# Four group buffers loaded three ahead, register loads moved a pair ahead, and row 1 begun inside the last pairs of the first experts

## The chip, the cores and the metric

One core of a Trainium2 chip runs the kernel. The metric is the time of one execution on the device in microseconds (us). One execution was also profiled; its trace gives all rows below. The engines are TensorE (PE; PEld are its weight loads, which overlap the matmuls), VectorE (DVE), ScalarE (ACT), GpSimd (POOL) and SyncE (SP), which only issues DMAs here.

## What is computed

Eight rows of 512 tokens with 128 features go through two layers. In layer 0 the normalised input goes through an attention with 16 heads, 16 memory keys each, a mix over heads before and after the softmax and only the top 8 scores kept, and beside it through a mixture of 8 experts of which every token uses 2:

```
xn = layernorm(x)
s  = talking_heads_attention(xn)                       # per row: 16 heads, top 8 of the scores
h  = silu((xn @ W1[e] + b1[e]) * (xn @ W3[e] + b3[e])) # for the token's 2 experts e of 8
g  = silu(sum_k p_k * (h @ W2[e_k] + b2[e_k]) @ Wf + bf)
x  = x + s * g
```

Layer 1 has another attention (over channels) and another mixture of experts with limited capacity, `x = x + s1 * silu(moe1)`.

## The kernel before, in words

After a set-up (to about 105 us) the kernel computes the attention of row 0 and, between its units, scatters all normalised tokens, sorted by expert, into the DRAM buffer `x0_slots` (line 691). Then comes the stage that the change is about: the experts of layer 0 for all rows at once. After it follow rows 1 to 7 of the attention, with layer 1's routing between them, then the second experts and the end.

The sorted tokens fill 72 tiles of 128 slots; each tile belongs to one expert, whose number stands in `tile_e` in SBUF. Four tiles are a *group* (`GROUPS0` = 18), two a *pair* (`DUOS0` = 36, index `d`). The order is written out by hand, each engine with its own list, joined by semaphores:

- SP loads group `q` from `x0_slots` (line 568) into `xg0[q % 2]`, once group `q - 2` has been turned (`xg0_turned`). In the same iteration it waits for the biased output of group `q - 4` and stores it (`store_y0`, line 562), and loads a row of `x` for layer 1 (line 576).
- PE, `turned0(q)` (recorded at line 1712): four transposes of the group into PSUM `tr`; ACT `high0` and DVE `low0` (lines 987, 1358) split them in a high and a low part.
- PE, `up0(d)` (line 1802): for each of the two tiles it reads the expert's number with a register load (`value_load`) and does three matmuls of 128x512 with that expert's W1 and W3.
- DVE, `hidden0(d)` (line 1366): adds the bias of the tile's expert, again with one register load per tile; POOL (line 879) multiplies the halves; ACT `tanh0` (993) and DVE `silu0` (1372) make the silu; PE `hh_turned0(d)` (1712), ACT `turned0(d)` (999) and PE `down0(d)` (1822) make the output in PSUM.
- ACT `y0_out(q)` (1005) copies a group's output to SBUF, once the store of group `q - 2` has landed; POOL `y0_bias(q)` (700) adds b2 with one register load per tile (the waiting time of its queue is at line 698).

PE's order in iteration `d` (lines 2030 to 2038) is `up0(d)`, in even iterations `turned0(d/2 + 1)`, then `hh_turned0(d - 2)` and `down0(d - 3)`. After the last pair PE waits for all copies (`y0_copied`), turns row 1 (`x_turned(1)`); ACT and DVE split it (1014, 1019, 1377); POOL, behind its last two biases, splits the folded key weights (`split_m`, 708 and 710) and copies the memory keys (`next_g`, 719); PE multiplies the keys (`keys`, 1870: three matmuls with split operands in rows 1 to 7, one in plain fp32 in row 0), ACT and DVE split them again, and the first scores (1841) begin. POOL enters row 1 only when the last stores have landed.

## Time and profile before

| | us |
|---|---|
| median of 3 runs (lowest, highest) | 1522.11 (1516.35, 1522.14) |
| the profiled execution | 1525.78 |
| its span in the trace | 1524.0 |
| PE busy / weight loads busy | 1395.9 (92%) / 1201.6 (79%) |
| DVE / ACT / POOL busy | 1102.7 (72%) / 809.9 (53%) / 888.6 (58%) |
| chain that ended last | PE 63%, DVE 13%, issue 8%, POOL 7%, ACT 3%, DMA 2% |

A share of the whole span is a mean over stages with different limits. "Issue" is time in which an engine waited for nothing that the profile shows; register loads have no record, so a wait for one looks like this. PEclk is the clock that was granted to TensorE as a share of full speed: 1.00 is 2.4 GHz, 0.50 is 1.2 GHz. Matmuls are pipelined, so the weight loads (PEld) show PE's holes better than the matmuls.

### The profile page before, as it was taken

What the parts mean: (1) busy time and instruction counts of PE and PEld (TensorE: products, weight loads), DVE (VectorE), ACT (ScalarE), POOL (GpSimd) and SP (SyncE); (2) the same over time, 40 slices, a digit from 0 to 9 for tenths busy, and PEclk for the clock granted to TensorE, in tenths of its full rate; (3) what the DMA queues carried; (4) which work ended last, traced back from release to release, by engine and by line L of the source; (5) the groups of instructions that cost most, each with busy time, mean ns of one, the idle gap of its engine ahead of it and who ended that gap; (6) DMA issues with size and microseconds to landing.
All of it is one profiled execution on the core that took longest, in us unless ns stands there. A gap on an engine that the chain in (4) does not pass through costs nothing.

```text
span 1524.0 us, 32740 instructions
## 1 busy us (share of the span) xinstructions
PE 1395.9 (92%) x10049; PEld 1201.6 (79%) x10049; DVE 1102.7 (72%) x3639; ACT 809.9 (53%) x1737; POOL 888.6 (58%) x1766
## 2 busy tenths in 40 slices
PE   5999998888799899999999999999999999899964
PEld 5558887777688789888988988898898889788842
DVE  7727775566587678878878887887887778654765
ACT  4546663444455556656665656666566566532321
POOL 5247773667666745655574565557456576723552
PEclk9999999999899999999999999999999999999997
DMA  7025001322500000000000000000000000012221
GB/s 242 15 94 187 22 23 54 105 77 64 159 15 9 17 11 9 8 13 16 8 17 12 9 10 12 15 9 17 12 10 7 6 24 9 10 43 69 75 78 41
DMA packets 70108, 62.27 MB, mean 41 GB/s; under 512 B 10808, under 2 KB 58019, under 8 KB 69938
## 3 DMA queue, kind: packets, MB, share of 16 engines
q1 hardware_dynamic: 61746, 44.96, 9.8%
q0 software_dynamic: 8192, 15.23, 3.4%
q8 instruction: 84, 1.38, 0.4%
q14 instruction: 86, 0.70, 0.2%
HBM read 32.88 MB, written 25.17 MB: 38 GB/s over the span
## 4 chain that ended last, share of the span: by engine, by line
PE 63%; DVE 13%; issue 8%; POOL 7%; ACT 3%; POOLq 2%; DMA 2%; DVEq 1%; SPq 0%; ACTq 0%
PE sa L1863 15%; PE sc L1841 11%; PE mb L1870 11%; PE tr L1852 7%; PE sc L1707 4%; DVE kept L1401 3%; DVE top L1391 3%; POOL attn L797 2%; PE mb L2077 2%; PE sc L1843 2%; PE sc L1802 2%; POOL x_slots L766 1%; PE sa L1907 1%; PE tr L1712 1%; PE sc L2065 1%
## 5 line engine op out<-in xcount | busy, mean ns | idle before, releaser
L797 POOL TENSOR_SCALAR attn<-kept,rden 128x128 f32<-128x128 f32 (+3 forms) x512 | 286.4, 559 | 368.5 <-DVE rden L1405 314.4
L1863 PE MATMUL sa<-wv,attnT 128*128 128x128 f32 x2560 | 383.5, 281 | 16.3 <-ACT wv L1010 15.2
L1391 DVE MAX8 top<-sc 128x8 f32<-128x144 f32 (+3 forms) x512 | 263.2, 514 | 174.0 <-PE sc L1843 172.1
L1841 PE MATMUL sc<-k_hl,x_hl 128*128 128x272 f32 (+3 forms) x1920 | 374.2, 315 | 3.1 <-issue 3.1
L1034 ACT ACTIVATE attnT<-tr 128x128 f32<-128x128 f32 (+3 forms) x512 | 223.7, 437 | 267.5 <-PE tr L1852 257.3
L1863 PEld LDWEIGHTS sa<-wv,attnT 128*128 128x128 f32 x2560 | 327.8, 193 | 44.7 <-ACT wv L1010 44.5
L1028 ACT ACTIVATE ex<-sc,nmax 128x144 f32<-128x144 f32 (+3 forms) x512 | 276.6, 540 | 94.3 <-DVE nmax L1393 86.2
L1841 PEld LDWEIGHTS sc<-k_hl,x_hl 128*128 128x128 f32 x1920 | 284.8, 192 | 22.7 <-issue 12.3
L1401 DVE SCALAR_TENSOR_TENSOR kept<-sc,top,ex 128x144 f32<-128x144 f32 (+3 forms) x512 | 289.4, 565 | 1.1 <-issue 1.1
L1852 PE MATMUL tr<-ident,attn 128*128 128x128 f32 x1280 | 230.0, 278 | 25.6 <-POOL attn L797 23.3
L1852 PEld LDWEIGHTS tr<-ident,attn 128*128 128x128 f32 x1280 | 139.6, 143 | 34.9 <-POOL attn L797 31.8
L802 POOL TENSOR_SCALAR attn_mem<-kept,rden 128x16 f32<-128x16 f32 x512 | 144.2, 282 | 0.0
L1870 PE MATMUL mb<-n_all,xnT 128*128 128x128 f32 x1024 | 142.1, 282 | 0.0
L1870 PEld LDWEIGHTS mb<-n_all,xnT 128*128 128x128 f32 x1024 | 126.2, 194 | 0.0
L1843 PE MATMUL sc<-causal,ident_h 128*128 128x128 bf16 x512 | 118.7, 232 | 0.0
L1870 PE MATMUL mb<-x_hl,w_hl 128*128 128x512 f32 x336 | 108.9, 433 | 5.1 <-POOL w_hl L710 3.7
L1010 ACT ACTIVATE k_hl<-mb 128x512 fp32r<-128x512 f32 x128 | 76.5, 597 | 62.9 <-PE mb L1870 62.7
L1383 DVE TENSOR_TENSOR k_hl<-mb,k_hl 128x512 fp32r<-128x512 f32 x128 | 88.5, 692 | 12.0 <-ACT k_hl L1010 11.3
L1405 DVE RECIPROCAL rden<-den 128x1 f32<-128x1 f32 x512 | 83.9, 164 | 17.8
L691 POOL DMA_INDIRECT x_slots<-arena,take x64 | 66.7, 1042 | 43.6 <-DVE take L1335 30.1
L1393 DVE TENSOR_SCALAR nmax<-top 128x1 f32<-128x1 f32 x512 | 78.7, 154 | 17.6
L1010 ACT ACTIVATE wv<-mb 128x512 f32<-128x512 f32 x128 | 76.1, 595 | 5.4 <-PE mb L1870 5.4
(330 smaller groups left out, 1993.0 us busy)
## 6 DMA issues: line engine op xcount, KB each, us to landing
x_slots<-sg SPq DMA_DIRECT2D x1, 4608.0 KB, 17.1
y_pick<-x_slots SPq DMA_DIRECT2D x18, 256.0 KB, 3.1
y_slots<-wv SPq DMA_DIRECT2D x18, 256.0 KB, 2.4
x_slots<-sg SPq DMA_DIRECT2D x1, 2560.0 KB, 17.3
fb<-L_ffn_b SPq DMA_DIRECT2D x2, 1024.0 KB, 10.4
arena<-L_attn_x SPq DMA_DIRECT2D x8, 256.0 KB, 3.2
fb<-L_ffn_W SPq DMA_DIRECT2D x8, 256.0 KB, 6.1
fb<-x_slots SPq DMA_DIRECT2D x16, 128.0 KB
```

Source lines behind the costliest of these rows:

```text
L797: pool.tensor_scalar(dst, src[:, NM:NM + P * (t + 1)], rden[:, t:t + 1], 1.0, ALU.mult, ALU.mult).then_inc(attn_ready.sem, 1)
L802: pool.tensor_scalar(attn_mem[:, t, 2 * (it % NIT) + head // NT, :], src[:, 0:NM], rden[:, t:t + 1], 1.0, ALU.mult, ALU.mult).then_inc(mem ...
L1010: return act.activation(dst, mb[:, :], ACT.Copy)
L1028: act.activation(keep_slot(ex, u), src, ACT.Exp, bias=nmax[:, t:t + 1]).then_inc(exp_done.sem, 1)
L1034: act.activation(turn_slot(attnT, u), tr[:, 0:P * (t + 1)], ACT.Copy).then_inc(attnT_ready.sem, 1)
L1391: dve.max(top8[:, t, :], src).then_inc(top_done.sem, 1)
L1401: dve.scalar_tensor_tensor(out=keep_slot(kept, u), in0=src, scalar=top8[:, t, 7:8], in1=keep_slot(ex, u), op0=ALU.is_ge, op1=ALU.mult, acc ...
L1841: pe.matmul(dst[:, lo:hi], x_hl[:, a, t * P:(t + 1) * P], k_hl[:, m, k, lo:hi], start=(i == 0), stop=(i == 2 and hi < w), skip_group_check ...
L1843: pe.matmul(dst[:, w - P:w], ident_h[:, :], causal[:, :], start=False, stop=True, skip_group_check=True).then_inc(sc_ready.sem, 1)
L1852: ins = pe.transpose(tr[:, j * P:(j + 1) * P], src[:, j * P:(j + 1) * P], ident[:, :])
L1863: ins = pe.matmul(sa[:, t * C:(t + 1) * C], src[:, j * P:(j + 1) * P], wv[:, j, k, :], start=False, stop=False, skip_group_check=True)
L1870: ins = pe.matmul(mb[:, at:at + width], lhsT, rhs, start=start, stop=stop)
```

## The change

It does four things. The groups get four buffers, two of them in `attn`, and SP loads up to three groups ahead of the one being turned; stores and loads of `x` move back in its list, and the first load into `attn` waits for the last transpose of row 0. The register loads leave `up0`, `hidden0` and `y0_bias` and stand ahead of the waits: PE and DVE load a pair ahead, POOL its four before it waits for the copy. Row 1 is turned and its high part made in iteration 36, between the last pairs. And in row 1 the first keys take the plain fp32 matmul, so that they need no split weights; the memory keys are copied ahead of the last two biases, and PE waits for the last copy only behind the first keys.

```
```diff
@@ -225,7 +225,7 @@
-xg0 = [y0_pick[:, i, :, :] for i in range(2)]
+xg0 = [y0_pick[:, i, :, :] for i in range(2)] + [attn[:, i * T:(i + 1) * T].rearrange("p (s c) -> p s c", c=C) for i in range(2)]
 x0T_hl = [[x_hl[:, i, :] for i in range(2)], [k_hl[:, i, 0, 0:T] for i in range(2)]]
@@ -318,7 +318,7 @@
 scattered0 = sem("scattered0")
-xg0_loaded = [sem("xg0_loaded0"), sem("xg0_loaded1")]
+xg0_loaded = [sem(f"xg0_loaded{i}") for i in range(4)]
 xg0_turned = sem("xg0_turned")
@@ -563,19 +563,21 @@
     for q in range(GROUPS0):
-        if q >= 2:
-            sp.wait_ge(xg0_turned, q - 1)
-        sp.dma_start(xg0[q % 2], x0_slots[q * T:(q + 1) * T].rearrange("(s p) c -> p s c", p=P)
-                     ).then_inc(xg0_loaded[q % 2], 16)
+        if q == 2:
+            sp.wait_ge(tr_ready.sem, tr_ready.at(1, 0))
         if q >= 4:
-            store_y0(q - 4)
-        if q == 2:
+            sp.wait_ge(xg0_turned, q - 3)
+        sp.dma_start(xg0[q % 4], x0_slots[q * T:(q + 1) * T].rearrange("(s p) c -> p s c", p=P)
+                     ).then_inc(xg0_loaded[q % 4], 16)
+        if q >= 7:
+            store_y0(q - 7)
+        if q == 4:
             sp.wait_ge(su_pe, SU_BIASES)
             sp.wait_ge(raw_read, 1)
-        if 2 <= q < B + 2:
-            sp.dma_start(x1_all[:, q - 2, :].rearrange("p (t c) -> p t c", c=C),
-                         x[q - 2].rearrange("(t p) c -> p t c", p=P)).then_inc(x1_in, 16)
-    for q in range(GROUPS0 - 4, GROUPS0):
+        if 4 <= q < B + 4:
+            sp.dma_start(x1_all[:, q - 4, :].rearrange("p (t c) -> p t c", c=C),
+                         x[q - 4].rearrange("(t p) c -> p t c", p=P)).then_inc(x1_in, 16)
+    for q in range(GROUPS0 - 7, GROUPS0):
         store_y0(q)
@@ -693,9 +695,9 @@
     def y0_bias(q):
+        es = [pool.value_load(tile_e[0:1, NT * q + j:NT * q + j + 1], min_val=0, max_val=E0 - 1) for j in range(NT)]
         pool.wait_ge(y0_copied, q + 1)
-        for j in range(NT):
-            e = pool.value_load(tile_e[0:1, NT * q + j:NT * q + j + 1], min_val=0, max_val=E0 - 1)
+        for j, e in enumerate(es):
             y = y0_sb[q % 2][:, j * C:(j + 1) * C]
@@ -880,13 +882,13 @@
             y0_bias(q - 2)
+    pool.wait_ge(up0_ps, DUOS0)
+    next_g(0, 0)
     for q in (GROUPS0 - 2, GROUPS0 - 1):
-    pool.wait_ge(up0_ps, DUOS0)
     split_m(0, 0)
     split_m(0, 1)
-    next_g(0, 0)
     take_puts(0)
@@ -1130,10 +1132,11 @@
             turned0(d - 2)
+        if d == DUOS0:
+            x_turned(1)
+            x_highs(1)
         if d >= 4 and d % 2 == 0:
             y0_out(d // 2 - 2)
-    x_turned(1)
-    x_highs(1)
     row(1, rest)
@@ -1357,12 +1360,16 @@
+    experts_of = {}
+
+    def load_experts(d):
+        experts_of[d] = [dve.value_load(tile_e[0:1, 2 * d + j:2 * d + j + 1], min_val=0, max_val=E0 - 1) for j in range(2)]
+
     def hidden0(d):
             dve.wait_ge(hu0_ready, d - 1)
-        for j in range(2):
-            e = dve.value_load(tile_e[0:1, 2 * d + j:2 * d + j + 1], min_val=0, max_val=E0 - 1)
+        for j, e in enumerate(experts_of.pop(d)):
             ins = dve.tensor_tensor(hb0[d % 2][:, j, :], bank(2 * (d % 2) + j),
@@ -1545,10 +1552,13 @@
     dve.wait_ge(routed0, 1)
+    load_experts(0)
     low0(0)
             hidden0(d)
+        if d + 1 < DUOS0:
+            load_experts(d + 1)
         if d:
@@ -1783,26 +1793,33 @@
     def turned0(q):
-        pe.wait_ge(xg0_loaded[q % 2], 16 * (q // 2 + 1))
+        pe.wait_ge(xg0_loaded[q % 4], 16 * (q // 4 + 1))
         pe.wait_ge(*((x0T_low, q) if q else (memT_ready.sem, memT_ready.at(0, 2))))
-        turn(tr, xg0[q % 2].rearrange("p s c -> p (s c)")).then_inc(xg0_turned, 1)
+        turn(tr, xg0[q % 4].rearrange("p s c -> p (s c)")).then_inc(xg0_turned, 1)
     tile_of = {}
+
+    def load_experts(d):
+        for i in (2 * d, 2 * d + 1):
+            tile_of[i] = pe.value_load(tile_e[0:1, i:i + 1], min_val=0, max_val=E0 - 1)
         q = d // 2
+        if d == 0:
+            load_experts(0)
         pe.wait_ge(x0T_low, q + 1)
             i = 2 * d + j
-            e = pe.value_load(tile_e[0:1, i:i + 1], min_val=0, max_val=E0 - 1)
-            tile_of[i] = e
+            e = tile_of[i]
             for n, (w, x_) in enumerate(PARTS):
         ins.then_inc(up0_ps, 1)
+        if d + 1 < DUOS0:
+            load_experts(d + 1)
@@ -1872,7 +1889,7 @@
     def keys(b, it, k, guard):
-        if b == 0:
+        if b == 0 or (b == 1 and it == 0):
             return misc(b, it, f"keys{k}", guard, [(0, T, mt_all[:, it, k, :], xnT[:, :], True, True)])
@@ -1946,6 +1963,8 @@
         guard = keys(b, 0, 0, guard)
+        if b == 1:
+            pe.wait_ge(y0_copied, GROUPS0)
         if tail:
@@ -2034,12 +2053,12 @@
             hh_turned0(d - 2)
+        if d == DUOS0:
+            x_turned(1, (x0T_low, GROUPS0))
         if d >= 3:
-    pe.wait_ge(y0_copied, GROUPS0)
-    pe.wait_ge(hh0T_ready, DUOS0)
-    x_turned(1, None)
+    pe.wait_ge(y0_copied, GROUPS0 - 1)
     for b in range(1, B):
```

## Rows read from the trace of the kernel before

**Rows 1.** Windows of 100 us: busy us (instructions) per engine, PEclk, DMA share, GB/s.

```profile
300.00:400.00 100.00, 86.12 (x511) 68.89 (x510) 58.64 (x101) 42.90 (x81) 64.38 (x91) 0.93 0.37 104
...
700.00:800.00 100.00, 96.73 (x777) 87.71 (x777) 79.67 (x291) 62.73 (x132) 62.73 (x145) 1.00 0.04 12
```

**Rows 2.** Windows, fine: pairs 2 to 34, one stall's aftermath, the first scores of row 1.

```profile
251.60:369.90 118.30, 108.80 (x649) 87.61 (x650) 78.62 (x115) 52.43 (x97) 76.88 (x92) 0.96 0.28 77
...
296.00:304.00 8.00, 6.99 (x31) 6.31 (x32) 1.71 (x4) 3.02 (x6) 2.47 (x4) 0.57 0.36 99
...
388.00:392.00 4.00, 3.39 (x12) 3.01 (x13) 1.05 (x4) 0.98 (x2) 0.01 (x1) 0.50 1.00 262
```

**Rows 3.** Waits of the weight loads, 251 to 370 us: us in total, times, longest.

```profile
PEld sc L1802 <- issue: 12.6, 30, 2.3
...
PEld tr L1712 <- DMA y_pick<-x_slots: 10.1, 6, 3.2
...
PEld sa L1712 <- DVE hh L1372: 2.4, 6, 0.6
```

**Rows 4.** Timeline of SyncE's DMA queue (start us, us), and line 568's times to landing.

```profile
290.86 0.36 SPq L562 DMA_DIRECT2D y_slots<-wv  x1
...
291.83 0.54 SPq L568 DMA_DIRECT2D y_pick<-x_slots  x1
...
DMA to landing us min/median/max: 2.6/3.1/5.1
```

**Rows 5.** Timeline of the pairs: start us, us, engine, line, count, [idle before <- releaser].

```profile
262.10 1.23 PEld L1802 LDWEIGHTS sc<-w_hl,x_hl 128*128 128x128 f32 x6
...
263.47 0.49 PEld L1712 LDWEIGHTS sa<-ident,hh 128*128 128x128 f32 x4
...
263.93 0.97 PEld L1822 LDWEIGHTS sc<-fb,attnT 128*128 128x128 f32 x8
...
265.82 0.53 PEld L1802 LDWEIGHTS sc<-w_hl,k_hl 128*128 128x128 f32 x3 [0.43 <-issue]
...
297.01 0.72 PEld L1712 LDWEIGHTS tr<-ident,y_pick 128*128 128x128 f32 x4 [3.25 <-DMA y_pick<-x_slots]
...
300.34 2.88 PE L1802 MATMUL sc<-w_hl,k_hl 128*128 x6
```

**Rows 6.** Timeline: what follows a register load, at the start and on POOL.

```profile
244.14 0.69 DVE L1358 TENSOR_TENSOR x_hl<-tr,x_hl 128x512 fp32r<-128x512 f32 x1
...
245.94 1.86 PE L1802 MATMUL sc<-w_hl,x_hl 128*128 x6 [2.57 <-issue]
...
248.86 1.44 DVE L1366 TENSOR_TENSOR h<-sc,fb 128x512 f32<-128x512 f32 x2 [4.03 <-issue]
...
280.13 1.66 POOL L879 TENSOR_TENSOR ht<-hu 128x512 f32<-128x512 f32 x1 [2.94 <-DVE hu L1366]
...
281.75 1.70 POOL L700 TENSOR_TENSOR wv<-wv,fb 128x128 f32<-128x128 f32 x4
```

**Rows 7.** Timeline of the end: from the last pair to the first scores of row 1.

```profile
369.97 1.65 PE L1802 MATMUL sc<-w_hl,k_hl 128*128 x6
...
377.28 0.42 PEld L1712 LDWEIGHTS sa<-ident,hh 128*128 128x128 f32 x4 [1.15 <-DVE hh L1372]
...
380.42 0.60 ACT L1005 ACTIVATE wv<-sc 128x512 f32<-128x512 f32 x1 [1.84 <-DMA y_slots<-wv]
...
384.62 0.36 SPq L562 DMA_DIRECT2D y_slots<-wv  x1
...
385.47 1.62 PE L1870 MATMUL mb<-x_hl,w_hl 128*128 128x512 f32 x3 [3.68 <-POOL w_hl L710]
...
388.61 0.89 PE L1841 MATMUL sc<-k_hl,x_hl 128*128 128x144 f32 x3 [1.53 <-issue]
...
391.99 0.21 POOL L719 CAST k_hl<-g_hl 128x32 fp32r<-128x32 f32 x1 [5.57 <-PE sc L1843]
```

**Rows 8.** Line 1870 in row 0, keys in plain fp32: duration ns min/median/max.

```profile
L1870 PE MATMUL mb<-xnT,mt_all x32: 592/595/1122, 105.4 to 218.4; 128*128 128x512 f32 x32
```

## The prediction, made before the change was run

> **What bounds the kernel now.** I read the windows first. Later in the kernel, in the attention rows, the weight loads of PE are busy 87.7 of 100 us; from 300 to 400 us, most of it experts' stage, they are busy 68.9 at a granted clock of 0.93 [rows 1]. So there is room here, and it is PE's room: from 251.6 to 369.9 us, pairs 2 to 34, the loads are busy 87.6 of 118.3 us, while DVE (78.6), POOL (76.9) and ACT (52.4) are below them [rows 2]. That is 118.3 / 33 = 3.58 us a pair, of which PE works 2.65. The view of waits says what fills the holes [rows 3]: 12.6 us in 30 holes before line 1802 end in nothing recorded ("issue"), 10.1 us in 6 holes before line 1712 end with the load of a group, 2.4 us with `silu0`.
>
> The DMA holes: SP issued a load at 291.83, only behind the store at 290.86, for which it had waited on POOL's bias; PE stood 3.25 us until 297.01 [rows 4, 5]. A load takes 2.6 to 5.1 us to land [rows 4], and with two buffers and that store ahead of it, it is issued one or two pairs before its use. After this stall the granted clock is 0.57 from 296 to 304 [rows 2], near the lower of the two levels (1.2 and 2.4 GHz), and the six matmuls of a pair take 2.88 us there [rows 5], where the pair at 369.97 takes 1.65 [rows 7].
>
> The issue holes are register loads. At the start `low0(0)` ends at 244.14 + 0.69 = 244.83 and the first matmul starts at 245.94: 1.11 us for one load with nothing to hide it [rows 6]. In the loop the second tile of a pair starts with a hole of 0.43 us at 265.82, while at 262.10 all six weight loads run in 1.23 us without one [rows 5]: there PE's queue ran far enough ahead of the engine. So a register load holds up only its queue, and costs what the work already queued doesn't cover.
>
> **The change part by part.** I add up on the profiled execution (1525.78 us, span 1524.0); the median of the three runs, 1522.11, is 3.67 below it, and I subtract the same sum from it.
>
> Loads three groups ahead. In the new list load `q` stands behind the turning of group `q - 4` and store `q - 8`. The output of group g is biased some six pairs after its first pair, so store `q - 8` is ready at about pair 2q - 10, and the load is needed at pair 2q - 2: eight pairs, over 20 us, against 5.1 at most [rows 4]. All 10.1 us of holes go. The slow clock behind the one at 297.01 goes too: six matmuls 2.88 - 1.65 = 1.2, and the turns and `down0` in the rest of those 8 us about 0.8 more. Sum -12.1; bounds -10.1 and -13. SP is not late with the stores, since what it passes now are loads whose condition is older than the store's. The eight loads of `x` move two iterations on and still end near pair 20; they are first needed in row 1. The two extra loads before the loop are issued behind the last transpose of row 0, whose work covers them: 0.
>
> Register loads a pair ahead. What they can give at most is the 12.6 us [rows 3]. What speaks against all of it: PE now has two of them in a row behind `up0`. If they take 1.11 each, that is 2.2 us beside 1.23 us of matmuls, and only the queue's lead covers the rest. The gapless pair shows that the lead can be large: for its second tile to start at once, both register loads were over while the turn and `down0` before it (0.49 + 0.97 us [rows 5]) still ran. DVE has two ahead of `silu0` and POOL four ahead of its adds. On POOL a product takes 1.66 us and then four adds with a register load before each run in 1.70 [rows 6]: four loads within 3.4 us, at most 0.85 each, with the engine working on. So the adds of a group may begin 3.4 us behind the issue of the odd product where they began 1.7 behind it, the next product is 1.7 late, and that is all the slack that product -> tanh -> silu -> turn has, as `hidden0` comes up to 1 us earlier by its own saving. I take half, -6.3: it is nearest to the row with a hole of 0.43 in 3.1 us, of which one in two should go. Bounds: -12.6, all hidden; above, +12, if instead of 0.35 a pair about 0.7 shows. The sum of both parts is 118.3 - 18.4 = 99.9 us, 3.03 a pair; the gapless work is 1.23 + 0.49 + 0.97 = 2.69 and half of the next turn, some 2.9 [rows 5].
>
> The rule in the Trainium skill, TensorE: Matmul & The Clock Gate, section "Architectural detail: the array is 16× 32×32, not 1× 128×128", says that TensorE's queue holds 64 instructions and those of the other three 8. By it PE's two register loads are always covered, and this part is worth the full 12.6; the rows show a lead of some twelve matmuls and holes all the same, so the sum goes by half, and the full sum is a rival below. The same page's 8 for POOL and DVE is not reached by the few instructions of a pair here.
>
> The start. DVE reads two numbers before `low0(0)`, up to 2.2 us of which 0.8 are covered: `low0(0)` may end 1.4 later. But the 1.11 behind it go, the hole in the first pair goes, and `hidden0(0)`, which had idled 4.03 until 248.86 [rows 6], starts about 0.9 earlier. I take -0.5, bounds -1.5 and +0.7.
>
> The end. Call the start of the last pair X = 369.97; the first scores came at 388.61, X + 18.6 [rows 7]. Before: last turn X + 7.3; last copy from 380.42 on, which had waited for a store, to X + 11.05; then `x_turned`, both copies, POOL's last bias and two splits, until the keys started at 385.47, released by POOL, with 1.62 us at a low clock; scores. After: `up0` 1.65, `hidden0` 1.44 without a register load, product 1.66, ACT's tanh 0.6, DVE's silu 0.7: the last turn at about X + 6.3. ACT now has two more copies (0.60 each, as at 380.42) between it and the last `turned0`, so that one ends at X + 8.5 and `down0(35)` at X + 9.6 (before X + 9.9). Keys in plain fp32 are two passes of 595 ns [rows 8], half overlapped, about 1.0: X + 10.6. The last copy waits for a store as before and ends at X + 10.7; ACT and DVE split the keys until X + 12.1: first scores at X + 12.1. -6.5; bounds -3 (if ACT, with the copies in its way, delays `down0` and keys by 3 more) and -8 (with the clock up, since 0.50 was granted from 388 to 392 [rows 2]). The second fp32 keys cost nothing: three split matmuls at full clock take as long.
>
> POOL behind it. It has biases 16 and 17 (about 1.8 each, the loads now before the wait), two splits (1.5), the copy of positions; I get X + 15.1, its last store lands at about X + 15.6, and its first scaling in row 1 is wanted near X + 16.4. So it is just covered. But before, POOL moved on at 391.99 only, 7.4 us behind the issue of the last store at 384.62 [rows 7], and the profile's releaser (PE's second scores) is not what its list waits for. If the 7.4 stay, POOL goes on at about X + 20.7, 4 late, and the first units of row 1, in which POOL also gathers, follow it. Bounds 0 and +4; I take +1.0.
>
> Sum: -12.1 - 6.3 - 0.5 - 6.5 + 1.0 = -24.4. 1525.78 - 24.4 = 1501.4 for the profiled execution; 1522.11 - 24.4 = 1497.7, so **1498**. The likeliest case's own range is 1493 to 1503. Rows 2 to 7 and the end are chained to the first scores of row 1 and should only shift.
>
> **The rivals.**
> 1. All register loads are hidden: the 12.6 in full, -30.7, 1491. For it: the gapless pair; against: `silu0` and POOL then become the next wait, as they already are in 2.4 us [rows 3].
> 2. Another wait takes over from the register loads (POOL's adds behind four loads, then tanh and silu), and a group stays at the 6.4 us that it takes where no DMA hole falls: 0 for that part, -18.1, 1504. For it: POOL's slack above; against: `hidden0` is earlier.
> 3. POOL is held at the door of row 1 as before: +4 in place of +1, -21.4, 1501.
> 4. The change does not do what it says of loads: they land late although issued early, or come in bunches with stores. Then DMA holes and clock stay: -12.3, 1510. Against: 5.1 us at most from issue to landing [rows 4].
> 5. The other side: POOL's register loads wait for the product ahead of them. A group's bias then goes product 1.66, four loads (0.85 to 1.11 each), adds 1.8, the other product 1.66, one after the other: 8.5 to 9.6 us a group against 7.16 now, 16.5 groups: +22 at the lower end, and with start and end +16, 1538. It decides from 7.5 us a group. Against: in the row of 1.70 us three such loads ran beside the adds [rows 6].
>
> **How the numbers follow.** Forecast 0.41, rival 1 0.14, rival 2 0.14, rival 3 0.12, rival 4 0.08, rival 5 0.04, and 0.07 for a change that gives under 7.6 us for reasons not seen here. Within 0.5% of 1522.11 (1514.5 to 1529.7) a measurement of this kernel cannot tell it from no change. Faster by more than that: 0.88; the same: 0.08 (half of it from the unseen reasons, some from rival 4 at its worst); slower: 0.04. The range for 8 in 10 reaches from rival 1, 1490, to rival 4, 1511.
>
> **What would show it.** Right: no idle before line 1712 that ends in a DMA; granted clock 1.00 all through the pairs; matmuls of a pair six in a row, without the hole; first pair to last 35 x 3.03 = 106 us, against 124; first scores 12 us after the last pair's start. Rival 2 would show as more idle before 1712 ending in `silu0`, and ACT waiting for POOL; rival 1 as 2.85 us a pair; rival 3 as idle on POOL before line 719 at the start of row 1. The forecast is wrong if a hole of 1 to 2 us stands behind every `up0`, or if POOL's adds begin more than 3.5 us behind the odd product.

## The result, and the profile after

The changed kernel takes 1506.44 us (median of 5 runs, 1503.04 to 1508.21); beside it the kernel before took 1522.14 us (5 runs, 1516.35 to 1524.72). The ratio is 0.9896, 95% interval 0.9869 to 0.9923: 15.7 us faster. The forecast was 1498, its range 1490 to 1511. The profiled execution of the changed kernel took 1503.04 us (span 1501.3), 22.7 less than that of before.

Windows of the changed kernel (columns as in [rows 1]): 300 to 400 us; then pairs 2 to 34 and four of the microseconds behind the first scores of row 1, which answer to [rows 2].

```profile
300.00:400.00 100.00, 87.79 (x562) 73.01 (x561) 70.78 (x139) 48.24 (x92) 69.86 (x113) 0.95 0.35 99
```

```profile
247.90:353.20 105.30, 101.43 (x651) 84.20 (x651) 87.84 (x118) 54.39 (x98) 74.80 (x93) 1.00 0.31 86
376.00:380.00 4.00, 3.48 (x7) 1.65 (x8) 0.71 (x3) 0.89 (x3) 3.56 (x8) 0.50 1.13 336
```

Pairs 2 to 34 take 105.3 us in place of 118.3 and PE is idle in 3.9 us of them in place of 9.5; DVE's busy time has grown from 78.6 to 87.8, although it has the same work. The waits of the weight loads, 247 to 353.2 us, against [rows 3]:

```profile
PEld sa L1722 <- DVE hh L1379: 8.2, 17, 1.1
PEld tr L1722 <- issue: 4.7, 13, 0.6
PEld sc L1817 <- issue: 0.6, 1, 0.6
```

No hole ends with a DMA any more, though the loads of groups land as late after their issue as before (line 570, against [rows 4]):

```profile
DMA to landing us min/median/max: 2.7/3.3/4.7
```

The holes ahead of the up matmuls (12.6 us) have become one of 0.6; but 8.2 us now end with DVE's `silu0`, where 2.4 did, and 4.7 stand ahead of the turn of a group, which follows the two register loads in PE's list. The timeline of the second pair of a group, against [rows 5]:

```profile
304.99 1.24 PEld L1817 LDWEIGHTS sc<-w_hl,x_hl 128*128 128x128 f32 x6
...
305.45 1.30 POOL L881 TENSOR_TENSOR ht<-hu 128x512 f32<-128x512 f32 x1 [0.64 <-DVE hu L1373]
...
305.81 1.50 DVE L1379 SCALAR_TENSOR_TENSOR hh<-hh,ht 128x512 f32<-128x512 f32 x1 [0.43 <-ACT hh L995]
...
306.54 0.42 PEld L1722 LDWEIGHTS tr<-ident,attn 128*128 128x128 f32 x4 [0.32 <-issue]
...
307.36 0.42 PEld L1722 LDWEIGHTS sa<-ident,hh 128*128 128x128 f32 x4 [0.39 <-DVE hh L1379]
...
308.43 0.78 DVE L1379 SCALAR_TENSOR_TENSOR hh<-hh,ht 128x512 f32<-128x512 f32 x1
...
311.36 1.24 PEld L1817 LDWEIGHTS sc<-w_hl,k_hl 128*128 128x128 f32 x6
```

Six matmuls in a row, as forecast, and 6.37 us from one group to the next (304.99 to 311.36). `silu0` takes 1.50 us where POOL's product runs beside it (the product ends at 306.75, `silu0` at 307.31) and 0.78 alone. Start and end of the stage, against [rows 6, 7]:

```profile
242.62 0.69 DVE L1361 TENSOR_TENSOR x_hl<-tr,x_hl 128x512 fp32r<-128x512 f32 x1 [0.81 <-issue]
...
243.84 1.65 PE L1817 MATMUL sc<-w_hl,x_hl 128*128 x6 [2.87 <-DVE x_hl L1361]
...
245.64 1.29 DVE L1373 TENSOR_TENSOR h<-sc,fb 128x512 f32<-128x512 f32 x2 [2.33 <-PE sc L1817]
...
353.19 1.64 PE L1817 MATMUL sc<-w_hl,k_hl 128*128 x6
...
360.92 0.87 PEld L1722 LDWEIGHTS sa<-ident,hh 128*128 128x128 f32 x4
...
363.97 1.02 PE L1887 MATMUL mb<-xnT,mt_all 128*128 128x512 f32 x2
...
364.17 0.60 ACT L1007 ACTIVATE wv<-sc 128x512 f32<-128x512 f32 x1 [1.34 <-PE sc L1839]
...
366.67 0.36 SPq L562 DMA_DIRECT2D y_slots<-wv  x1
...
366.67 0.53 PE L1858 MATMUL sc<-k_hl,x_hl 128*128 128x144 f32 x3 [1.68 <-DVE k_hl L1390]
...
368.13 0.19 POOL L808 COPY put<-take 128x8 uint32<-128x8 uint32 x1
...
373.89 0.21 POOL L721 CAST k_hl<-g_hl 128x32 fp32r<-128x32 f32 x1 [5.57 <-issue]
```

The first scores come 13.5 us behind the last pair's start in place of 18.6. But POOL's first act of row 1 comes 7.2 us behind them in place of 3.4. PE then waits for the attention tiles that POOL normalises, 364 to 385 us:

```profile
PE tr L1869 <- POOL attn L799: 4.6, 2, 3.3
PE sc L1858 <- DVE k_hl L1390: 1.7, 1, 1.7
```

and behind that wait the granted clock is 0.50 (the window above), the lower level.

**Not all of the 22.7 us is the change's.** These windows lie in code that the diff doesn't touch, before first:

```profile
100.00:120.00 20.00, 16.59 (x69) 9.76 (x68) 7.73 (x27) 6.57 (x15) 6.09 (x11) 0.91 0.67 194
440.00:450.00 10.00, 7.89 (x50) 6.89 (x48) 7.53 (x29) 4.80 (x10) 4.71 (x13) 0.83 0.10 34
```

```profile
100.00:120.00 20.00, 16.47 (x87) 10.70 (x86) 10.05 (x36) 8.15 (x17) 7.76 (x15) 1.00 0.72 206
440.00:450.00 10.00, 9.98 (x78) 8.80 (x78) 7.42 (x29) 7.19 (x16) 6.60 (x14) 1.00 0.05 16
```

The stage begins 2.4 us earlier (DVE's first instruction ahead of `low0(0)` at 241.00 in place of 243.41), with nothing changed ahead of it but SP's list. And between POOL's second and third copy of slot numbers, 428.4 to 554.1 us before and 409.6 to 530.7 after, the same code took 4.6 us longer at a lower clock:

```profile
428.40:554.10 125.70, 115.34 (x875) 103.57 (x874) 92.75 (x338) 69.45 (x147) 77.63 (x180) 0.96 0.04 12
```

```profile
409.60:530.70 121.10, 110.44 (x874) 99.34 (x873) 92.25 (x338) 69.60 (x147) 77.98 (x180) 1.00 0.04 13
```

From the profile's marks, up to POOL's first act of row 1 (391.99 against 373.89) the gain is 18.1 us: 2.4 ahead of the stage, 1.4 at its start, 13.0 in the pairs, 1.3 from the last pair to that act (5.2 less to the scores, 3.8 more behind them). 4.6 us more come in the rows behind it, whose code is the same but for the first keys, nearly all between those two copies. Some 7 of the 22.7 thus go with the clock; the medians differ by 15.7.

### The profile page after: what moved, and what is told of

The parts are those of the page before. It is cut to its first block, busy times and chain, and to the rows that moved or that the text cites. A ratio compares the mean times of both kernels' runs of the same rounds, so it can differ in the third digit from the quotient of the medians.

```text
span 1501.3 us, 32735 instructions
## 1 busy us (share of the span) xinstructions
PE 1381.2 (92%) x10047; PEld 1192.5 (79%) x10047; DVE 1110.9 (74%) x3639; ACT 812.6 (54%) x1737; POOL 887.6 (59%) x1766
## 4 chain that ended last, share of the span: by engine, by line
PE 64%; DVE 13%; POOL 8%; issue 7%; ACT 3%; POOLq 3%; DMA 1%; DVEq 1%; SPq 0%; ACTq 0%
PE sa L1880 16%; PE sc L1858 12%; PE mb L1887 11%; PE tr L1869 8%; PE sc L1717 4%; DVE kept L1408 3%; DVE top L1398 2%; POOL attn L799 2%; PE mb L2096 2%; PE sc L1860 2%; POOL wv L702 2%; POOLq L698 2%; POOL ht L881 1%; POOL x_slots L768 1%; PE sa L1924 1%
## 5 line engine op out<-in xcount | busy, mean ns | idle before, releaser
L799 POOL TENSOR_SCALAR attn<-kept,rden 128x128 f32<-128x128 f32 (+3 forms) x512 | 288.3, 563 | 358.8 <-DVE rden L1412 286.6
L1858 PE MATMUL sc<-k_hl,x_hl 128*128 128x272 f32 (+3 forms) x1920 | 370.4, 312 | 3.2 <-DVE k_hl L1390 1.7
L1858 PEld LDWEIGHTS sc<-k_hl,x_hl 128*128 128x128 f32 x1920 | 281.3, 190 | 22.6 <-issue 12.5
L1869 PE MATMUL tr<-ident,attn 128*128 128x128 f32 x1280 | 229.3, 277 | 29.5 <-POOL attn L799 27.2
L1869 PEld LDWEIGHTS tr<-ident,attn 128*128 128x128 f32 x1280 | 139.3, 142 | 38.8 <-POOL attn L799 35.4
L1887 PE MATMUL mb<-n_all,xnT 128*128 128x128 f32 x1024 | 141.7, 281 | 0.0
L1887 PEld LDWEIGHTS mb<-n_all,xnT 128*128 128x128 f32 x1024 | 125.7, 193 | 0.1
L1887 PE MATMUL mb<-x_hl,w_hl 128*128 128x512 f32 x330 | 104.9, 426 | 1.4 <-DVE x_hl L1384 1.4
L1390 DVE TENSOR_TENSOR k_hl<-mb,k_hl 128x512 fp32r<-128x512 f32 x128 | 88.5, 692 | 12.7 <-ACT k_hl L1012 12.1
## 6 DMA issues: line engine op xcount, KB each, us to landing
fb<-L_ffn_b SPq DMA_DIRECT2D x2, 1024.0 KB, 10.1
```

The source lines that it names most:

```text
L799: pool.tensor_scalar(dst, src[:, NM:NM + P * (t + 1)], rden[:, t:t + 1], 1.0, ALU.mult, ALU.mult).then_inc(attn_ready.sem, 1)
L1858: pe.matmul(dst[:, lo:hi], x_hl[:, a, t * P:(t + 1) * P], k_hl[:, m, k, lo:hi], start=(i == 0), stop=(i == 2 and hi < w), skip_group_check ...
L1869: ins = pe.transpose(tr[:, j * P:(j + 1) * P], src[:, j * P:(j + 1) * P], ident[:, :])
L1887: ins = pe.matmul(mb[:, at:at + width], lhsT, rhs, start=start, stop=stop)
```

## The experiments

Twelve kernels were run. The marks of the stage, read from each one's timeline; PE is its busy time between the starts of these pairs, `silu0` the mean duration of DVE's instruction from 255 to 345 us:

| kernel | median us (ratio to before, 95% interval) | pair 2 to 35, us | PE | silu0 | pair 35 to scores | scores to POOL |
|---|---|---|---|---|---|---|
| before | 1522.14 | 118.28 | 108.8 | 0.79 | 18.64 | 3.38 |
| after | 1506.44 (0.9896, 0.9869 to 0.9923) | 105.31 | 101.4 | 1.10 | 13.48 | 7.22 |
| p1_buffers | 1515.22 (0.9961, 0.9945 to 0.9978) | 108.24 | 106.5 | 0.71 | 19.98 | 3.38 |
| p2_loads | 1520.24 (0.9988, 0.9972 to 1.0003) | 114.52 | 101.5 | 1.12 | 18.04 | 3.38 |
| p3_hand | 1521.21 (1.0006, 0.9988 to 1.0025) | 112.89 | 106.5 | 0.78 | 13.85 | 9.18 |
| u1_pool | 1510.45 (0.9931, 0.9915 to 0.9948) | 105.43 | 99.5 | 1.22 | 12.69 | 9.34 |
| u2_pe | 1515.25 (0.9962, 0.9947 to 0.9977) | 111.49 | 108.6 | 1.15 | 12.65 | 7.86 |
| u3_dve | 1513.54 (0.9957, 0.9938 to 0.9976) | 109.30 | 101.0 | 0.85 | 13.83 | 7.59 |
| w_pe_end | 1523.40 (1.0006, 0.9984 to 1.0028) | 120.00 | 108.1 | 1.26 | 14.80 | 7.59 |
| x_parts | 1501.16 (0.9865, 0.9844 to 0.9887) | 99.43 | 88.2 | 0.98 | 13.04 | 7.23 |
| s_split | 1505.36 (0.9907, 0.9880 to 0.9934) | 103.64 | 98.6 | 0.93 | 12.91 | 7.60 |
| v_wait_late | 1506.07 (0.9905, 0.9875 to 0.9935) | 105.30 | 101.4 | 1.11 | 13.58 | 7.21 |
| y_puts | 1502.28 (0.9882, 0.9845 to 0.9919) | 105.44 | 102.0 | 1.14 | 13.58 | 2.42 |
| z_both | 1500.95 (0.9868, 0.9846 to 0.9890) | 102.92 | 98.8 | 0.93 | 12.74 | 2.81 |

Three profiles with the loop as in the change (after, v_wait_late, y_puts) agree within 0.14 us on it; before and p3_hand, whose loops are the same code with DMA holes in it, differ by 5.4. PE's busy time is not its work alone: over the same matmuls it reads from 98.6 us (s_split) to 108.8 (before). The start varies with the clock: in u1_pool the window of the first pairs reads

```profile
244.00:248.00 4.00, 4.00 (x12) 3.22 (x13) 1.01 (x2) 0.28 (x1) 0.00 (x0) 0.50 0.04 13
```

where the changed kernel has 1.00; so pair 2 starts 8.8 us behind the stage's start there and 6.9 in the changed kernel, though PE's list is the same.

### Each part alone, and POOL's loads undone

**p1_buffers**: before with the four buffers, their semaphores and SP's new list alone.

```diff
-    pe.wait_ge(xg0_loaded[q % 2], 16 * (q // 2 + 1))
+    pe.wait_ge(xg0_loaded[q % 4], 16 * (q // 4 + 1))
...
```

> The kernel before with the four buffers and the loads three ahead alone. In the kernel before, the loop (start of pair 2 to start of pair 35) takes 118.3 us, in the changed one 105.3, where 99.9 were forecast. Theory 1 (the buffers brought nearly all of the loop's gain, the register loads about 1 us): loop 105 to 107 us, time 1508 to 1511. Theory 2 (the register loads brought several us, and the early loads less than the 12.1 forecast): loop 109 to 113 us, time 1512 to 1516. First scores of row 1 still 18.6 us after the start of the last pair in both.

**p2_loads**: before with the register loads of PE, DVE and POOL as in the change, nothing else.

> The kernel before with the register loads of PE, DVE and POOL moved ahead of the waits, alone. Theory 1 (worth about 1 us by themselves): loop 116 to 119 us, with 10 us or more of DMA holes still there, time within 3 us of before. Theory 2 (worth several us): loop 110 to 114 us. A third way: with a shorter pair the group loads come even later, so that the holes that end in a DMA grow by what the register loads give, and the loop stays at 118 although the issue holes of 12.6 us are gone.

**p3_hand**: before with the new end of the stage and start of row 1 alone.

> The kernel before with the hand-over to row 1 alone (row 1 turned in iteration 36, plain keys, memory keys ahead of the last biases). Loop unchanged, 118 us. The first scores come about 13.5 to 14.5 us after the start of the last pair (18.6 before, 13.5 in the changed kernel). POOL's first instruction of row 1 came 3.4 us after the first scores before and 7.2 after them in the changed kernel. If POOL is held by a fixed time behind its own list, it comes here at about 22 us after the last pair's start as before, the gain is given back but for about 1 us, and the time is within 2 us of before. If it follows the scores, the time is 4 to 5 us below before.

**u1_pool**: the changed kernel with POOL's register loads back between its adds.

```diff
     pool.wait_ge(y0_copied, q + 1)
-    for j, e in enumerate(es):
+    for j in range(NT):
+        e = pool.value_load(tile_e[0:1, NT * q + j:NT * q + j + 1], min_val=0, max_val=E0 - 1)
```

> The changed kernel with POOL's register loads put back between its adds; PE and DVE keep theirs ahead. Theory 1 (the four register loads in a row delay POOL's adds, then its next product, tanh, silu and the turn on PE, and set the 6.38 us of a group): POOL's idle of 1.03 us before each bias goes, PE's 15.5 us of waits for silu fall below 6, the loop falls from 105.3 to 99 to 102 us, the time by 3 to 6 us against the changed kernel (1506.4). Theory 2 (PE's own two register loads in a row behind up0 set the pace): loop 105 to 106, as in the changed kernel.

Measured. The buffers alone give 0.39%: no hole ends with a DMA, the pairs take 108.2 us, between the ranges of theory 1 (105 to 107) and theory 2 (109 to 113), and the time is theory 2's. The register loads alone give nothing that can be told from zero. Their pairs, at 114.5 us, are in no named range (110 to 114, 116 to 119, 118), but it is the third way that is seen: from 253 to 367 us the turn of a group waits 14.2 us for DMAs in 9 holes, where it waited 10.1 in 6, and the holes ahead of the up matmuls that end in nothing recorded have shrunk from 12.6 to 0.8 us. The hand-over alone gives nothing either: the scores are 4.8 us earlier, POOL's first act 5.8 later behind them. The three ratios multiplied give 0.9955; together they give 0.9896. So the parts are worth about twice as much together (each ratio is known to 0.2 or 0.3% only, so the factor is rough). The waits in p2_loads say why: a shorter pair pays only once the loads are early. POOL's loads are worth nothing in the loop (105.43 against 105.31: theory 2). At its end they are: in u1_pool POOL's last eight adds stand with 0.2 to 0.6 us between most of them, its copy of slot numbers begins 16.3 us behind pair 35 in place of 14.9, and its first act of row 1 comes 22.0 behind it in place of 20.7. The rest of the 4 us in the medians goes in part with the slow start shown above.

### What sets the pace of a group

**x_parts**: the third of the three parts of each up matmul is left out.

```diff
-    for n, (w, x_) in enumerate(PARTS):
+    for n, (w, x_) in enumerate(PARTS[:2]):
...
-                        start=(n == 0), stop=(n == 2))
+                        start=(n == 0), stop=(n == 1))
```

> The kernel after, but the first experts' up matmuls leave out the third of their three parts (low weights times high inputs): 4 matmuls of 128x512 a pair in place of 6, so its output is a little less exact. The question is what sets the pace of a group (two pairs, 6.37 us in the kernel after, 105.3 us from the start of pair 2 to that of pair 35). Theory A, PE's own work is the pace (98% busy there by the profile): four matmuls of about 0.27 us less in a group, 16.5 groups, the stretch falls by 10 to 18 us, to 87 to 95, and the run to about 1490. Theory B, the chain DVE's bias add, POOL's product, ACT's tanh, DVE's silu (1.5 us where it meets the product) is the pace: the stretch stays at 104 to 106 and PE's share of busy time falls. Theory C, PE's register loads between its matmuls are the pace: as A, since they stand in the same row of work.

**s_split**: POOL's product in two halves.

```diff
-    pool.tensor_tensor(hu0[d % 2].rearrange("p (j n) -> p j n", j=2), hb0[d % 2][:, :, 0:HID0],
-                       hb0[d % 2][:, :, HID0:2 * HID0], ALU.mult).then_inc(hu0_ready, 1)
+    for j in range(2):
+        ins = pool.tensor_tensor(hu0[d % 2].rearrange("p (j n) -> p j n", j=2)[:, j, :],
+                                 hb0[d % 2][:, j, 0:HID0], hb0[d % 2][:, j, HID0:2 * HID0], ALU.mult)
+    ins.then_inc(hu0_ready, 1)
```

> The kernel after, with POOL's product (128x512, 1.29 us) cut into two of 128x256, so that DVE's silu, which took 1.50 us wherever the product ran beside it against 0.78 alone, waits for half a product at most. Theory B (the chain over POOL and DVE is the pace of a group, and their meeting stretches it): silu's mean falls from 1.10 us towards 0.9, PE's turn of the hidden values starts up to 0.4 us earlier in each group, and the stretch from pair 2 to pair 35 falls from 105.3 by 2 to 6 us, to 99 to 103. Theory A (PE's own work is the pace): silu gets shorter, PE's wait for it of 0.16 us a group goes at most, the stretch stays at 103 to 106 and the run's time with it, within 0.3% of 1506.

Neither theory holds alone. Without a third of its up matmuls PE's busy time falls by 13.3 us, but the pairs by 5.9 only; the rest became idle time, 11.2 us of 99.4, whose largest part waits for `silu0`, and that for ACT's tanh (window of the pairs; waits from 255 to 345 us):

```profile
252.20:351.60 99.40, 88.15 (x584) 70.55 (x585) 82.69 (x118) 54.36 (x98) 74.16 (x92) 1.00 0.33 91
```

```profile
DVE hh L1379 <- ACT hh L995: 12.7, 15, 1.7
PEld sa L1722 <- DVE hh L1379: 10.3, 19, 1.7
```

So at 6.37 us a group PE's own work and the chain bias add, product, tanh, silu are nearly level: with less on PE the chain sets 6.0. Theory C, the register loads, gave the same figures as A and was not told apart by this run. Cutting the product shortens `silu0` from 1.10 to 0.93 us and the pairs by 1.7 us (2.4 in z_both), below the 2 to 6 of theory B and within the 103 to 106 of theory A; PE's busy time falls with them from 101.4 to 98.6 us, although it has the same matmuls. The medians, 1505.4 and 1506.4, don't show it.

That `silu0` and the product hold each other is shown from both sides. In the changed kernel the product is first and `silu0` gets 1.50 us (above). In p1_buffers `silu0` is first, and the product is held:

```profile
315.21 0.68 DVE L1374 SCALAR_TENSOR_TENSOR hh<-hh,ht 128x512 f32<-128x512 f32 x1
...
315.38 1.66 POOL L881 TENSOR_TENSOR ht<-h 128x512 f32<-128x512 f32 x1
```

Whoever begins first has its full speed, the other ends late by what it stood: 1.66 us for a product that takes 1.29 alone, 1.50 to 1.83 (in y_puts) for a silu that takes 0.68 to 0.79. The Trainium skill, SBUF — State Buffer, section "Who interferes with whom", says that a VectorE instruction with two SBUF inputs and a GpSimd instruction that reads SBUF block each other through a shared read interface, and that the order of issue decides who waits; these rows agree, and the bias adds, with one input in PSUM, are not stretched here (0.68 us).

### Where the register loads cost

**u2_pe**: the changed kernel with PE's loads back, one ahead of each tile.

```diff
-    e = tile_of[i]
+    e = pe.value_load(tile_e[0:1, i:i + 1], min_val=0, max_val=E0 - 1)
+    tile_of[i] = e
...
     ins.then_inc(up0_ps, 1)
-    if d + 1 < DUOS0:
-        load_experts(d + 1)
```

> The kernel after, with PE's register loads back inside each pair, one ahead of each tile. The stretch from pair 2 to pair 35 was 105.3 us in the kernel after, 105.4 with POOL's loads undone and 108.2 with all three engines' undone. If PE's two loads a pair carry that difference of 2.9 us, the stretch is 108 to 109 and the run about 3 us above the kernel after. If it was DVE's loads that did, the stretch stays at 105 to 106. If the loads run ahead only where PE's own queue is full, it may be worse: up to 112.

**u3_dve**: the changed kernel with DVE's loads back, one ahead of each bias add.

```diff
-    for j, e in enumerate(experts_of.pop(d)):
+    for j in range(2):
+        e = dve.value_load(tile_e[0:1, 2 * d + j:2 * d + j + 1], min_val=0, max_val=E0 - 1)
...
-        if d + 1 < DUOS0:
-            load_experts(d + 1)
```

> The kernel after, with VectorE's register loads back inside each pair, one ahead of each bias add. In the kernels where these loads ran ahead, VectorE's silu of 128x512 took 1.10 to 1.15 us on average in the loop of pairs, against 0.71 in the kernel with the four buffers alone. Theory F (the early loads let silu begin beside POOL's product, which holds it until the product ends): silu's mean falls back to 0.7 to 0.8, and the stretch from pair 2 to pair 35 stays within 105.3 plus or minus 1.5 us, since PE's own work is 97% of it. Rival (VectorE's loads stand in the chain that hands the banks back to PE): the stretch grows by 0.1 us or more a pair, to 108 to 112, and the run by 3 to 6 us.

**w_pe_end**: PE's pair of loads behind the down matmuls instead of behind the up matmuls.

```diff
     ins.then_inc(up0_ps, 1)
-    if d + 1 < DUOS0:
-        load_experts(d + 1)
...
     if d >= 3:
         down0(d - 3)
+    if d + 1 < DUOS0:
+        load_experts(d + 1)
```

> The kernel after, with PE's pair of register loads moved from right behind the up matmuls to the end of the iteration, behind the down matmuls. The stretch from pair 2 to pair 35 was 105.3 us with the pair of loads behind the up matmuls and 111.5 with one load ahead of each tile. If the loads cost PE wherever they stand once they are together, the stretch stays at 104 to 107, with the idle time of the weight loads moved from the turns to the up matmuls. If behind the up matmuls they are hidden by the matmuls still in PE's queue and here they are not, it grows to 108 to 112. If they are cheaper here, it falls below 104.

Undoing PE's loads costs 6.2 us in the pairs, undoing DVE's 4.0 (theory F falls: `silu0` got shorter and the pairs longer), undoing all three 2.9. These don't add. What the place does is plain in w_pe_end, whose 120.0 us are above the highest range given (108 to 112). PE's weight loads there:

```profile
315.84 0.97 PEld L1837 LDWEIGHTS mb<-fb,attnT 128*128 128x128 f32 x8
317.52 1.23 PEld L1817 LDWEIGHTS sc<-w_hl,x_hl 128*128 128x128 f32 x6 [0.71 <-issue]
```

Holes like this one, up to 0.8 us, stand ahead of nearly every pair, 24 of them with 11.8 us in 90, and the loop is 14.7 us longer. Register loads do have records, in the view of their source line, though not in the timelines or the busy times. The two of this place, and the two in the changed kernel behind the `up0` that starts at 304.99 above:

```profile
L1804 PEldq TENSOR_LOAD <-tile_e x2: 296/298/300, 316.0 to 316.7; - x2
L1804 PEldq FUSED_REGOPS  x2: 151/151/151, 316.4 to 317.0; - x2
```

```profile
L1804 PEldq TENSOR_LOAD <-tile_e x2: 297/360/424, 305.1 to 305.8; - x2
```

One load takes PE's list about 0.7 us (0.30 for the load, 0.15 for arithmetic on the register, the rest between them), and from the first of two to the next weight load it is 1.5 us in both (316.0 to 317.52, 305.1 to 306.54). What differs is what runs meanwhile: eight weight loads of `down0`, 0.97 us, leave 0.71 of hole; six of `up0`, 1.24 us, leave 0.32. In the changed kernel such holes stand ahead of 13 of the 16 turns, 0.4 us on average. The prediction cited the Trainium skill's page TensorE: Matmul & The Clock Gate for a queue of 64 instructions, which would hide PE's loads always; here they are not always hidden: in these rows the first load stands only 0.1 to 0.2 us behind the start of the matmuls ahead of it, so no more than those were queued.

### Row 1's door

**v_wait_late**: POOL's waits for the stores and the cleared slots only ahead of its first gather.

```diff
-    for half in range(2):
-        pool.wait_ge(y0_stored[half], 16 * (GROUPS0 // 2))
-    pool.wait_ge(slots_cleared, 16)
     for b in range(1, B):
...
+    if b == 1 and it * UNITS + u == 1:
+        for half in range(2):
+            pool.wait_ge(y0_stored[half], 16 * (GROUPS0 // 2))
+        pool.wait_ge(slots_cleared, 16)
...
+    if (b, it, u) == (1, 0, 3):
+        for half in range(2):
+            act.wait_ge(y0_stored[half], 16 * (GROUPS0 // 2))
```

> The kernel after, with POOL's waits for the last stores of the expert tiles and for the cleared slots moved from ahead of row 1 to just ahead of row 1's first gather; ACT waits for the same stores before it first writes into their buffers. POOL idled 5.57 us ahead of its first act of row 1 in both kernels. Theory D (it stands for the landing of the last store, issued 7.2 us before it moves on): POOL's first copy for row 1 comes within 1 us of the first scores (7.2 us in the kernel after), PE's wait of 3.5 us for POOL's normalised tile there goes, and row 1's later marks come 3 to 4 us earlier, less what the late wait gives back at the gathers. Theory E (POOL stands for something else: the scores, or its own instructions between): the copy stays 5.6 us behind POOL's last act and nothing moves.

**y_puts**: the copy of the slot numbers for row 1, with the drain behind it, ahead of the pairs.

```diff
     normalise(1, 0, -1)
+    take_puts(0)
...
     split_m(0, 1)
-    take_puts(0)
```

> The kernel after, with POOL's copy of row 1's slot numbers and the drain behind it moved from the hand-over to row 1 to the place ahead of the pairs, where POOL idles 14 us. In all ten kernels profiled so far POOL idled 5.45 to 5.57 us between that copy and its first copy for row 1, whatever stood ahead of it and wherever its waits were. Theory G (it is the drain behind the copy, or what comes with it): POOL's first copy for row 1 comes 0.5 to 2 us behind the first scores in place of 7.2, PE's wait of 3.5 us for POOL's normalised tile goes, and the mark in row 1 (the normalised row) comes 2 to 4.5 us earlier. Theory H (POOL is held at this place of its program by something else, as the fetch of its instructions): POOL idles 5 us and more behind its last act wherever the copy stands, and row 1 does not move.

Theory D falls: without those waits POOL stood 5.45 us in place of 5.57. With the copy moved, POOL at the same place:

```profile
367.92 0.45 POOL L712 TENSOR_TENSOR w_hl<-mt_all,w_hl 128x128 fp32r<-128x128 f32 x1
369.28 0.21 POOL L721 CAST k_hl<-g_hl 128x32 fp32r<-128x32 f32 x1 [0.91 <-DMA y_slots<-wv]
```

The 5.57 us have gone with it; what is left, 0.91, is the last store's landing, and of PE's wait of 4.6 us 1.3 remain:

```profile
PE tr L1869 <- POOL attn L799: 1.3, 1, 1.3
```

From the first scores to the normalised row in row 1 it takes 49.7 us in place of 54.1: theory G. The two were moved together, but the drain has a record of its own, in the view of its source line. In the changed kernel at row 1's door, the same for the next copy of this form (at 409.56 us), and in y_puts at the new place:

```profile
L809 POOLq DRAIN  x1: 5938/5938/5938, 367.7 to 367.7; - x1
```

```profile
L809 POOLq DRAIN  x1: 2202/2202/2202, 408.3 to 408.3; - x1
```

```profile
L809 POOLq DRAIN  x1: 7434/7434/7434, 231.0 to 231.0; - x1
```

It begins while earlier work still runs on POOL. The first ends at 373.6, 5.3 us behind the copy's end, the second 0.7 behind it; in y_puts the copy ends at 233.1 and the drain again 5.3 us later, inside the 13.8 us in which POOL has nothing to do. So the move hid the drain and did not shorten it. It is the first drain behind the scatters of row 0; of the later ones only that at the kernel's very end stays as long behind POOL's last work. Why, no run shows. The time is 4.2 us below the changed kernel's median, though the two intervals overlap; the marks of the profiles are what shows it.

**z_both**: y_puts and s_split together.

> The kernel after with both edits that helped alone: POOL's copy of row 1's slot numbers ahead of the pairs (1502.3 us in its runs; 4.4 us less from the first scores of row 1 to the normalised row), and POOL's product in two halves of 128x256 (stretch from pair 2 to pair 35 103.6 us in place of 105.3, at 1505.4 us in its runs). If PE's own work leaves the halves a little room, the sum is 1500 to 1502 us, the stretch 103.5 and the first scores 13 us behind pair 35. If the 1.7 us of the halves were one execution's luck, the stretch is 105 to 105.5 and the time that of the early copy alone, 1502 to 1503.

1500.95 us, the lowest median of the table: ratio to before 0.9868 (0.9846 to 0.9890). That is 5.5 us below the changed kernel's median, with intervals that still overlap. The pairs take 102.9, the scores come 12.7 behind pair 35, POOL 2.8 behind them: both gains were there again, so the halves' 1.7 was not one execution's luck.

## Why the prediction was right in direction and 8 us too low

**DMA holes and clock: the mechanism right, the size too large.** Loads issued three groups ahead are never waited for, landing as late as ever; the granted clock is 1.00 all through the pairs. The term was -12.1. The same loop code took 118.3 us in one profile and 112.9 in another, so its clock and holes vary by 5.4; the buffers alone bring it to 108.2. So -10.0 against the profile that I argued on, but -4.7 against the other, and 5 us in the medians. I had priced one execution's stall and clock as if they were in each. How often the runs without a profile had them is not shown.

**Register loads: the term that was mis-sized.** -6.3 was forecast; the pairs went from 108.2 (buffers alone) to 105.3: -2.9. The step that failed was to take half of the holes in the weight loads as time to be won. They stood in part beside matmuls that still ran: PE itself was idle in 9.5 of the 118.3 us [rows 2], and in 1.8 of 108.3 once the DMA holes were gone. But the idle time is too low a measure, for the holes also stretch what is recorded as busy. The up matmuls from 255 to 345 us, buffers alone and changed kernel (one of two lines each):

```profile
L1804 PE MATMUL sc<-w_hl,x_hl 128*128 x84 | 25.2, 422 | 0.4 <-issue 0.2
```

```profile
L1817 PE MATMUL sc<-w_hl,x_hl 128*128 x89 | 24.2, 407 | 0.0
```

That is 1.80 us for six in the one and 1.63 in the other, some 5.5 us in 33 pairs. Of these and the idle 1.8, 2.9 were won; the rest went into new waits: 4.7 us of holes ahead of the turns, from two loads in a row, and 8.2 us for `silu0`, where 2.5 were with the buffers alone. The gain moved the `silu0` of DVE into POOL's product, which no step had priced: the 1.66 us that the prediction took for a product [rows 6] was a held one, in a kernel where the unheld take 1.27 to 1.29. Nor does a register load in the loop take the 1.11 us that it feared, but 0.7.

Rival 2, a group that stays at 6.4 us, is closest to what came: in the profile of before 11 of 16 groups take 6.1 to 6.8 us, in the changed kernel 13 of 16 take 6.36 or 6.37. Both its signs are there, idle before the turn that ends in `silu0` (2.4 to 8.2 us) and ACT waiting for POOL's product (12.8 to 23.9 us from 255 to 345). But it named POOL's adds behind four loads as the cause, and u1_pool shows that they are not; PE's own work with the silu close behind is what x_parts and s_split leave.

**The start**: -0.5 forecast, -1.4 measured, in a place where the clock alone makes 2 us (u1_pool).

**The end**: -6.5 forecast, -5.2 measured. The last turn came at X + 7.7 in place of X + 6.3: PE waited 2.1 us for a `silu0` of 1.74 us, held by the product, and the granted clock behind that was 0.72 from 358 to 364 us, so that `down0` took 1.91 us.

**POOL at the door**: +1.0 taken, +3.8 measured: rival 3. Its row, 5.57 us of idle, was read as a wait for the last store, since the store's issue stood 7.4 us ahead (7.2 in the changed kernel). It was the drain behind POOL's copy: 5.57 in each of the eleven kernels that had it and the waits there, and 5.45 without the waits, whatever was in front. Moving the scores ahead of it only laid it bare. The rival's mark, POOL going on at X + 20.7, was met exactly (20.70) for a reason that it did not have: POOL's own list reached X + 15.1, as forecast, and 5.6 us of drain followed, where the rival added 7.4 to the last store's issue. That the two sums agree is luck. Of the -5.5 for end and door together -1.3 was left at POOL's first act.

Added up, the five terms measured in the profiles are -10.0 - 2.9 - 1.4 - 5.2 + 3.8 = -15.7, for -24.4. That the medians differ by the same 15.7 is partly chance, since the first of them holds one execution's clock.

Rivals 2 and 3 together would have given 1522.11 - 24.4 + 6.3 + 3 = 1507; 1506.4 was measured. No probability had been given to the two at once. Rivals 1, 4 and 5 are out: `silu0` became the wait, no load is late, and POOL's loads cost nothing in the loop (at the door, 1.3 us).

Open: why undoing PE's or DVE's loads alone (111.5, 109.3) is worse than undoing all (108.2); and why the first drain ends 5.3 us behind the copy, wherever the two stand, and the next 0.7.

## What to carry to other kernels

Before adding up holes, look at what else the engine shows: the holes in the weight loads (11.6 us with the buffers alone) were far too high a price, the idle time of the matmuls (1.8) too low, and 2.9 were won. Where a stage is made shorter ahead of another engine's fixed piece of work, find what that engine does there and move it into its idle time: one moved copy and drain were worth 4.4 us in the profiles, more than all register loads in the pairs. And price parts of a change together: a faster step ahead of a late load only waits longer for it.

## What the runs showed of the hardware

- A DVE instruction with both inputs in SBUF and a POOL product held each other: 0.68 to between 1.50 and 1.83 us for the one, 1.29 to 1.66 for the other, by who was first.
- A register load took about 0.7 us of PE's list. Two in a row left holes of up to 0.8 us ahead of nearly each pair behind `down0` (w_pe_end), and 0.4 us on average, ahead of 13 of 16 turns, behind six queued matmuls (after).
- The first drain on POOL behind the scatters of row 0 ended 5.3 us behind the copy of 128x8 ahead of it, at two places of the program (367.7 us in the changed kernel, 231.0 in y_puts); the next one 0.7 us behind.
- The same first pairs were run at a granted clock of 0.50 in one kernel and 1.00 in another with the same list for PE, with 2 us between them.
